# Attention on one core: the look-ahead of the scores cut from eight rounds to six, and the rows of maxima sent two rounds later

**Trace summary.** How to read it: one execution, slowest core, us unless ns; L and a number is a source line. 1 busy time by engine, 2 the same in 40 slices (tenths; PEclk the granted TensorE clock), 3 DMA queues, 4 the chain that set the end, 5 groups by cost and what they waited for, 6 DMA issues and landing times.

```text
span 3087.7 us, 38338 instructions
## 1 busy us (share of the span) xinstructions
PE 2821.6 (91%) x14300; PEld 2207.9 (72%) x14330; DVE 1640.5 (53%) x2297; ACT 1169.8 (38%) x1858; POOL 906.6 (29%) x763
## 2 busy tenths in 40 slices
PE   7787878778787879999999999999999999999998
PEld 5565656556565647888888888888887777777775
DVE  4655465554646463444443443434466656665766
ACT  3433343342434342434344443434433333333331
POOL 2554545544545451113021130302212112202100
PEclk8898989888888889999999999999999999999998
DMA  4132222322222234001010100103120000101001
GB/s 160 43 85 73 69 56 69 76 69 56 69 83 48 78 88 165 14 34 48 0 48 0 48 28 20 48 0 109 61 63 34 28 28 28 41 19 36 28 28 41
DMA packets 54372, 163.55 MB, mean 53 GB/s; under 512 B 9696, under 2 KB 10720, under 8 KB 44640
## 3 DMA queue, kind: packets, MB, share of 16 engines
q1 hardware_dynamic: 54240, 161.79, 17.1%
HBM read 85.73 MB, written 25.17 MB: 36 GB/s over the span
## 4 chain that ended last, share of the span: by engine, by line
PE 83%; SPq 6%; DVE 5%; DMA 3%; issue 2%; ACT 0%; POOL 0%; DVEq 0%
PE bank L818 45%; PE bank L844 11%; SPq L434 6%; PE bank L395 4%; PE bank L474 4%; PE bank L564 4%; PE bank L983 3%; DVE Of L584 3%; PE bank L520 3%; PE bank L608 3%; PE bank L410 2%; DMA QK<-stage 2%; PE bank L575 1%; DVE negmax L481 1%; PE bank L294 1%
## 5 line engine op out<-in xcount | busy, mean ns | idle before, releaser
L818 PE MATMUL bank<-h,up 128*128 128x512 f32 x6144 | 1431.5, 391 | 0.3 <-issue 0.3
L818 PEld LDWEIGHTS bank<-h,up 128*128 128x128 f32 x6144 | 1149.9, 188 | 240.8 <-issue 1.0
L481 DVE TENSOR_REDUCE negmax<-bank 128x1 f32<-128x512 f32 x512 | 346.2, 688 | 329.9 <-PE bank L474 325.4
L533 ACT ACTIVATE PT<-bank 128x512 f32<-128x512 f32 x512 | 302.9, 596 | 375.6 <-PE bank L520 371.1
L474 PE MATMUL bank<-QK 96*128 96x512 f32 x512 | 247.2, 483 | 211.0 <-DMA QK<-stage 131.3
L844 PE MATMUL bank<-hidden,dn 128*128 128x512 f32 x1536 | 367.6, 389 | 0.0
L835 ACT ACTIVATE act<-bank 128x512 f32<-128x512 f32 x256 | 153.2, 598 | 493.7 <-PE bank L818 345.3
L874 DVE TENSOR_TENSOR prod<-bank,act 128x512 f32<-128x512 f32 x128 | 88.5, 692 | 472.4 <-PE bank L818 472.4
L844 PEld LDWEIGHTS bank<-hidden,dn 128*128 128x128 f32 x1536 | 288.3, 188 | 59.8
L318 POOL TENSOR_TENSOR nrm<-nrm 128x4 f32<-128x4 f32 x69 | 20.1, 291 | 917.8 <-DVE nrm L308 914.2
L474 PEld LDWEIGHTS bank<-QK 96*128 96x128 f32 x512 | 115.3, 225 | 229.0 <-issue 135.9
(11 more groups left out here) (119 smaller groups left out, 3073.5 us busy)
## 6 DMA issues: line engine op xcount, KB each, us to landing
QK<-stage SPq DMA_DIRECT2D x384, 128.0 KB, 2.3
xr<-x SPq DMA_DIRECT2D x24, 1024.0 KB, 4.8
xn<-x SPq DMA_DIRECT2D x23, 1024.0 KB, 4.8
x<-xr SPq DMA_DIRECT2D x16, 1024.0 KB, 3.9
rawB<-wB SPq DMA_DIRECT2D x16, 768.0 KB, 5.7
rawC<-wC SPq DMA_DIRECT2D x16, 512.0 KB, 3.6
out<-xr SPq DMA_DIRECT2D x7, 1024.0 KB, 3.9
QK<-mrow SPq DMA_DIRECT2D x256, 2.0 KB
```

The source lines that it names most:

```text
L481: dve.reduce_max(negmax[:, c:c + 1], shared_bank(b, ("score", n, j))[:, :], AX.X, negate=True).then_inc(s_nm, 1)
L533: act_.activation(PT[k % 2][:, 2 * half:2 * half + 2, hh], bank[E_BANK[r % 2]][:, :].rearrange("p (t q) -> p t q", t=2), ACT.Exp).then_inc ...
L818: mm = pe.matmul(bank[to][:, :], up[:, p, a, D * half + 128 * kt:D * half + 128 * kt + 128], h[:, par, c, kt], start=(k == 0), stop=(k == 11))
```

**Timings so far.**

| what | before |
|---|---|
| median of 3 runs | 3082.52 us (3079.73 to 3088.35) |
| profiled execution, its time / its span | 3089.5 us / 3087.7 us |
| TensorE matmul busy | 2821.6 us (91%) |
| VectorE busy | 1640.5 us (53%) |
| ScalarE busy | 1169.8 us (38%) |
| GpSimd busy | 906.6 us (29%) |
| granted TensorE clock, mean | 0.945 |
| granted clock, 290 to 1140 us (attention) | 0.84 to 0.90 in stretches of 170 us |
| granted clock, from 1310 us on | 0.99 to 1.00 |

**Reference program.**

```python
attn = jax.nn.softmax(scale * jnp.einsum('bnqd,bnkd->bnqk', q, k), axis=-1)
o = jnp.einsum('bnqk,bnkd->bnqd', attn, v)
o = o.transpose(0, 2, 1, 3).reshape(b, l, dm)
return o @ W_o.T
```

**Patch.**

`score_of` gives the first score that belongs to a round of the shifted scores. Before, in round r of octet k, it is score 4 + r of octet k + 1 for r < 4 and score r - 4 of octet k + 2 from then on; after, score 2 + r of octet k + 1 for r < 6 and score r - 6 of octet k + 2. The rows of octet k + 1 are transposed, split and placed after round 6 of octet k in place of round 4, and the shared banks' order follows. The prologue computes two scores of the second octet in place of four.

```diff
 def score_of(k, r):
-    return (k + 1, 4 + r) if r < 4 else (k + 2, r - 4)
+    return (k + 1, 2 + r) if r < 6 else (k + 2, r - 6)
...
             order.append(("score",) + score_of(k, r))
-            if r == 4:
+            if r == 6:
                 order.append(("row", k + 1, 0))
             if r == 6 and k == 0:
                 order.append(("norm_rows", 0, 0))
...
                         project_pair(pe, jobs, b, k // 2, sum(PROJECT[:i]), sum(PROJECT[:i + 1]))
-                    if r == 4 and (k + 1 < OCT or not last):
+                    if r == 6 and (k + 1 < OCT or not last):
                         rows(pe, b, k + 1)
...
                     probs(act_, b, k, r)
-                    if r == 4 and (k + 1 < OCT or not last):
+                    if r == 6 and (k + 1 < OCT or not last):
                         rows_hi(act_, b, k + 1)
...
                         neg_max(dve, b, n, j)
-                    if r == 4 and (k + 1 < OCT or not last):
+                    if r == 6 and (k + 1 < OCT or not last):
                         rows_lo(dve, b, k + 1)
...
-            for j in range(4):
+            for j in range(2):
                 scores(pe, -1, OCT + 1, j)
-                project_first(1, 0, 3 * j, 3 * j + 3)
+                project_first(1, 0, 6 * j, 6 * j + 6)
                 if j == 0:
                     rows(pe, -1, OCT)
...
             neg_max(dve, -1, OCT + 1, 0)
             rows_lo(dve, -1, OCT)
-            for j in range(1, 4):
-                neg_max(dve, -1, OCT + 1, j)
+            neg_max(dve, -1, OCT + 1, 1)
```

**After the run.** Run time went up by 0.53%.

| | before | after |
|---|---|---|
| median of 3 runs | 3082.52 us | 3100.23 us (3099.68 to 3100.70) |
| ratio to before, 95% interval | | 1.0053 [1.0035, 1.0071] |
| the same, measured again beside other kernels | 3084.61 us (17 runs) | 3097.84 us (6 runs), 1.0044 [1.0029, 1.0060] |
| span of the traced execution | 3087.7 us | 3097.8 us |

A forecast was written before the change was run, and what follows sets the result against it. TensorE was taken to set the attention stage's pace, losing time to waits inside octet pairs. Gains of 5 to 7 us less 4.7 us per tile, over seven tiles, with +12 us in the last, gave -6 us: 3077 us, range 3040 to 3115.

The forecast's parts named there:

- nearly all of the stack wait: Inside a pair of octets, 7.4 us of row waits were to swallow nearly all of TensorE's wait for stacked QK, longest 5.49 us.
- a tile's first row wait: Between octets 0 and 1, TensorE's 1.38 us idle becomes about 3.0 us with its own low-clock stretch: 4.7 us per tile.
- the last tile: Without a third stack, it gets two row waits for nothing, about +12 us with its low clock.
- the row wait and what it swallows: Every octet but a tile's first waits about 3.7 us for rows; this swallows the wait behind VectorE's normalisation, 79.6 us before.
- its way to the other side: Stack issued behind later rows still costs 2 us waits and a third low stretch per pair, about 5 us: up to 3180 us.
- the low clock behind a wait: After a 3 us wait TensorE's clock stays at 0.80 over 15.5 us, 3.1 us lost; two such stretches per pair before and after.
- the gain per pair: Each pair of octets in attention takes about 1.7 to 2.5 us less; three pairs per tile, hence 5 to 7 us.

**Why the prediction was wrong.**

It gave 3077 us, 6 us faster; measured were 3100 us, 18 us slower. The time lay inside the range, the direction was wrong. Two steps failed. The longer waits for the rows were to swallow nearly all of the stack wait (TensorE's wait for the stacked Q and K of a new group), and 39 us of it stayed. And each pair of octets was to gain 1.7 to 2.5 us, where it gained 0.3 to 0.7 us. That the time lay in the range is in part luck, since two costs were put too high as well: that of a tile's first row wait (4.7 us, about 1.2 in the traces) and that of the last tile (12 us, measured 4).

The sum itself leaned to one side, too. A gain of 5 to 7 us less a cost of 4.7 us is 0.3 to 2.3 us a tile, not 2.7, or 0.3 to 2.8 us with three times 1.7 to 2.5. Seven tiles less 12 us in the last then give anything from 10 us slower to 7 us faster; the -6 us stood at the favourable end of that, without a reason.

**The main cause, shown.** The change moves the transpose of the row maxima to the end of round six, where only round seven is left to hide a chain of 4.4 us: transpose, two small splits, four DMA issues in a row (2.4 us), landing. TensorE now waits 3.5 us on average in each of 56 octets, 194 us in all, where it waited 11 us for rows. That takes the place of 92 us of stack waits and 79 us of normalisation waits, and isn't quite paid by them. With the late rows alone (the prologue's too), and the scores as far ahead as before, the kernel took 3159.9 us against 3085.3 us; with the whole change but the rows transposed ahead of the sums and values of the same round, it took 3046.0 us. So the late rows cost 75 us, the shorter look-ahead gives 60 us back, and the sign of the whole hangs on some 2 us of covering work.

**Right: the row wait and what it swallows.** The prediction gave waits for rows of 3.7 us per octet and 3.0 us for a tile's first; the trace has 3.5 to 3.7 us in all but three of them (the longest 3.9 us), and mostly 2.6 us for a tile's first. The wait behind VectorE's group normalisation was to vanish and did, from 79.6 to 0.5 us.

**Wrong: "nearly all of the stack wait" would be swallowed.** Of the 131.3 us in 25 waits before, 39.3 us in 22 waits are left: two long ones at the start, 10.3 us together, and 1.0 to 2.7 us in the middle of most pairs of octets. The prediction had named this as its way to the other side and priced it at 2 us for each pair, with an added stretch of low clock. That stretch didn't come behind most of these waits (behind the 1.29 us one at 809.87 us the clock was 1.00) but did behind the few long ones (0.57 over 3.5 us behind the 2.41 us one at 841.55 us). Two things were mis-sized. First, twelve stack DMAs stand behind the four row DMAs in one issue queue. In the queue's timeline before, and after:

```profile
788.67 2.42 SPq L509 DMA_DIRECT2D QK<-mrow  x4
792.49 7.75 SPq L434 DMA_DIRECT2D QK<-stage  x12
```

```profile
797.70 2.42 SPq L509 DMA_DIRECT2D QK<-mrow  x4
800.22 7.75 SPq L434 DMA_DIRECT2D QK<-stage  x12
```

Before, the queue was free when round seven's shifted scores were issued (791.91 us) and the stack began 0.58 us later. After, they were issued at 796.82 us, the queue was busy with rows until 800.1 us, and the stack began 3.40 us later. Of the two rounds won, 1.9 us at full clock, 2.8 us went to the queue. What shortened the stack wait from 5.49 to 1.29 us was the row wait itself, 3.65 us ahead of the first score, and the slower rounds behind it, some 1.5 us (an estimate: what is left of the sum 5.49 + 2.8 - 1.9 - 3.65 - 1.29). The Trainium skill, "DMA: Bandwidth & Descriptors", section "Issuing engines are not separate DMA queues", says that initiating DMAs on several engines saves just the sequencer's time, and calls it usually small beside the DMA. Here the trace differs: the four issues took 2.42 us, the last landing about 1 us more, and this issuing stands in the path. No run here moved the rows to another queue.

Second, the low clock behind a wait, put at 3.1 us lost, was taken from the longer stretches. The windows (after the stretch: busy time and instructions of each engine, then the granted clock, the DMA share and GB/s), two waits of before and then one of after:

```profile
802.10:809.30 7.20, 7.17 (x52) 4.27 (x52) 2.36 (x4) 1.46 (x3) 2.01 (x1) 0.59 0.02 3
815.40:822.00 6.60, 6.53 (x19) 5.27 (x20) 3.84 (x8) 3.01 (x8) 1.15 (x1) 0.52 0.00 0
```

```profile
801.20:804.60 3.40, 3.40 (x10) 2.92 (x11) 1.13 (x2) 1.46 (x3) 3.20 (x2) 0.52 0.80 183
804.60:808.60 4.00, 3.98 (x22) 3.25 (x21) 2.78 (x5) 2.83 (x5) 0.00 (x0) 1.00 0.88 203
```

In these two of before about 3 us were lost each ((1 - 0.59) x 7.20 and (1 - 0.52) x 6.60), in this one of after 1.6 us ((1 - 0.52) x 3.40). With 3.1 us lost behind the row wait, round six would have come some 1.5 us later, about as late as the stack; only two rounds were slow, round six was there at 808.6 us, and the stack landed 1.3 us later. A shorter low stretch so turned partly into a wait. These are single examples: behind another row wait, of 3.67 us, the kernel after ran 6.8 us at the low clock, and behind a normalisation wait of 3.05 us the kernel before ran at the full clock:

```profile
234.70:241.50 6.80, 6.80 (x20) 5.71 (x21) 2.49 (x4) 3.09 (x5) 3.19 (x2) 0.52 0.84 194
```

```profile
393.00:396.40 3.40, 3.40 (x17) 2.73 (x18) 3.13 (x6) 2.01 (x6) 1.08 (x1) 1.00 0.00 0
```

In all, the row waits didn't bring more low clock: the mean granted clock rose from 0.945 to 0.951. The Trainium skill, "TensorE: Matmul & The Clock Gate", section "HAM oscillation — how this bites in real kernels", tells of a kernel whose waits for DMAs drop the clock for the work behind each of them; the trace agrees for the row wait shown, with 0.52 (nearly all of it at 1.2 GHz) behind the 3.65 us and 1.00 (2.4 GHz) after that, but it isn't so behind every wait: the clock was 1.00 behind the DMA wait of 1.29 us.

**Wrong: the gain per pair.** It was reckoned from one pair of 34.1 us (802.13 to 836.20 us), the longest in the trace, as 1.7 to 2.5 us. From the first to the third group change of a tile, over seven tiles, a pair lasts 32.0 us before and 31.3 us after, 0.7 us less, and 31.7 and 31.4 us in a second trace of each, 0.3 us less. One tile, cut at the same points of its work, shows the balance (us):

| stretch of the sixth tile | before | after | change |
|---|---|---|---|
| its start to the first shifted matmul of octet 1 | 10.21 | 11.70 | +1.5 |
| from there to that of octet 2 | 9.57 | 14.56 | +5.0 |
| from there to the output projection | 114.57 | 108.12 | -6.5 |
| output projection | 8.96 | 8.94 | 0 |

The prediction put all that costs, 4.7 us a tile, in the first line, and had the lines below gain 5 to 7 us: it counted the row wait ahead of octet 2 in a pair whose gain it took from the inside. Here the first line costs 1.5 us and the lines below gain 1.5 us, so in this tile it comes out even. Over the seven tiles the means are +1.2 us to octet 1, +4.4 us from there to octet 2, and -5.1 us for the rest (-4.7 us in the second traces).

Timed, the seven tiles and the prologue together cost 9 us (with the change everywhere but in the last tile, where scores and rows caught up with the order of before, the kernel took 1.0029 [1.0019, 1.0040] times the time of before). That is about 1.3 us a tile, where the prediction had a gain of 0.3 to 2.7 us.

**Wrong in size: the last tile.** Right that two row waits meet nothing there to take the place of; with these two alone late the kernel took 1.0013 [1.0004, 1.0022] times the time of before, 4 us and not 12. They brought 7.55 us of waits and took away 2.7 us of waits for GpSimd, which leaves 4.9 us. So little or nothing is left for the low clock that the prediction had added, and why isn't shown. In the last octet TensorE waits for ScalarE between rounds (0.2 to 0.45 us each), so slower matmuls may be hidden there; that wasn't tested.

**What stays open.** How the 9 us are spread over the seven tiles isn't settled. TensorE's listed waits in them sum to 203.8 us after and 196.1 us before, with 201.6 and 195.9 us in the second traces, so 6 to 8 us more; the rest is within what the low clock moves between executions. Two ways out weren't run: the rows at the end of round five, the earliest that the shorter look-ahead allows, since an octet's last score is computed in that round, and the rows issued from another engine's queue.

**What to carry to other kernels.**

A look-ahead has two ends: what is gained where its input is awaited is paid where its product is. Before moving a hand-over later, add up the chain behind it (here 4.4 us, more than half of it DMA issues in one queue, and longer where an engine in it is busy with other work) and count the work of the waiting engine that is left to cover it; if there are independent matmuls in the same round, issue the hand-over ahead of them (here 3046.0 us in place of about 3098). And price a repeated pattern by its mean over the whole trace: one pair of octets, picked as an example, was 2 us longer than the mean, more than the effect in question.

**What the runs showed of the hardware.**

The stretch of low clock behind a wait isn't a fixed price, and the length of the wait doesn't give it: behind row waits of 3.65 and 3.67 us in one trace it lasted 3.4 us (granted clock 0.52) and 6.8 us (0.52), and behind normalisation waits of 3.05 and 3.08 us in another nothing (1.00 over 3.4 us) and 6.6 us (0.52). Equal tiles of one kernel lasted 140.0 or 143.4 us, with nearly nothing between in the kernel before, and which tiles were long changed from one execution to the next, with the waits equal to 0.4 us in 222. A trace of one execution therefore can't place a difference of 0.3%, where the paired timings could.
